# Attention pooling on eight cores: masks and constants shared by place, 32 rows turned instead of 24, six early pairs in six banks

## The edit

- Places are counted modulo 4 over the whole core: masks, row constants and place columns are held per block of four quads (4 blocks) instead of per group (7). The place of a quad no longer depends on where its group starts.
- The third load of constants is dropped; w2_row, place, less_high, less_middle and pick are in the second. row_at and group_of_row are gone: row constants come from 16 small matmuls of bias_of_place with w2_lin, in one step after the fourth quad, instead of two steps through VectorE.
- x_weights is written by 4 operations instead of 16, relu_weights by one on w2 and w2_lin.
- x comes in chunks of 1, 1, 2, 2, 2, 4, 4, 8, 8, 16 and 16 rows, x_tok in two halves of the rows, each in two pieces of the partitions.
- The first six pairs go to six banks (three of w_banks), so they wait for no relu; bias_of_rows comes after the third pair, no longer after the first.
- SPREAD_GROUPS is 2: 32 rows are spread and multiplied, 32 are turned. The orders of all engines behind group 1 are changed to fit.
- GpSimd scales a mask before it has the constant, and builds weights meanwhile.

```diff
-SPREAD_GROUPS = 3
+SPREAD_GROUPS = 2
+BLOCKS = QUADS // PLACES
+BLOCK_ROWS = PLACES * QUAD
-X_CHUNKS = [2, 2, 4, 4, 4, 8, 8, 16, 16]
+X_CHUNKS = [1, 1, 2, 2, 2, 4, 4, 8, 8, 16, 16]
+EARLY_PAIRS = 2 * H_BANKS
-SECOND = {"w1b": H, "b1": 1, "w2": 1, "a": 1, "b2": 1}
-THIRD = {"w2_row": H, "row_at": P, "group_of_row": GROUPS, "place_of_column": PLACES * USED, "place": PLACES,
-         "less_high": 1, "less_middle": 1, "pick": HALF * QUAD}
+SECOND = {"w1b": H, "b1": 1, "w2": 1, "a": 1, "b2": 1, "w2_row": H, "place": PLACES, "less_high": 1,
+          "less_middle": 1, "pick": BLOCK_ROWS}
...
+            return (w_banks[:, pair - H_BANKS, :] if H_BANKS <= pair < EARLY_PAIRS else h_bank[pair % H_BANKS])
...
-            sp.dma_start(x_tok[:, :, :, :], x_tok_in).then_inc(x_tok_loaded, 16)
+            for i in range(2):
+                rows = slice(i * TOK_SLOTS * QUAD, (i + 1) * TOK_SLOTS * QUAD)
+                for part in (slice(0, WHOLE), slice(WHOLE, PART_TOKENS)):
+                    sp.dma_start(x_tok[part, :, rows, :], x_tok_in[part, :, rows, :]).then_inc(x_tok_loaded[i], 16)
...
             pool.wait_ge(mask_loaded, 16)
+            mask_low_for(0)
+            build_w(POOL_QUADS[2])
             pool.wait_ge(const_ready, 1)
-            mask_for(0)
-            build_w(POOL_QUADS[2])
+            mask_add_for(0)
...
-            for k in range(GROUPS):
-                for r in range(GROUP_QUADS[k]):
-                    rows = slice(row_of(k, r, 0), row_of(k, r, QUAD - 1) + 1)
-                    own = x_weights[:, rows, :].rearrange("p n (q u) -> p n q u", u=PLACES)[:, :, :, r]
-                    done = nc.vector.tensor_scalar(own, of("cand")[:, rows].unsqueeze(2).to_broadcast([P, QUAD, PARTS]),
-                                                   wx[:, 1:2], wx[:, 0:1], ALU.mult, ALU.add)
-            done.then_inc(x_weights_ready, 1)
+            for j in range(BLOCKS):
+                block_x = x_weights[:, j * BLOCK_ROWS * USED:(j + 1) * BLOCK_ROWS * USED + PLACES]
+                own = block_x.rearrange("p (r s) -> p r s", s=QUAD * USED + 1)[:, :, 0:QUAD * USED].rearrange(
+                    "p r (g u) -> p r g u", u=USED)[:, :, :, 0:USED:PLACES]
+                block_cand = of("cand")[:, j * BLOCK_ROWS:(j + 1) * BLOCK_ROWS].rearrange("p (r g) -> p r g", g=QUAD)
+                nc.vector.tensor_scalar(own, block_cand.unsqueeze(3).to_broadcast([P, PLACES, QUAD, PARTS]),
+                                        wx[:, 1:2], wx[:, 0:1], ALU.mult, ALU.add).then_inc(x_weights_ready, 1)
+            dve.wait_ge(bias_ready, 1)
+            for part in range(PARTS):
+                nc.vector.tensor_copy(bias_of_place[:, :, :, part * PLACES:(part + 1) * PLACES],
+                                      bias[:, :].rearrange("p (j r g) -> p j g r", r=PLACES, g=QUAD)
+                                      ).then_inc(bias_placed, 1)
+            build_w(5)
             dve.wait_ge(const_summed, 1)
-            nc.vector.tensor_tensor(const_of_group[:, :], of("group_of_row"), const_ps.to_broadcast([P, GROUPS]),
-                                    ALU.mult).then_inc(const_grouped, 1)
-            build_w(5)
-            dve.wait_ge(row_const_summed, 1)
-            nc.vector.tensor_scalar(row_const[:, :], row_const_ps, of("b2"), None, ALU.add).then_inc(const_ready, 1)
-            nc.vector.tensor_copy(ones_at[:, :, :], of("place").unsqueeze(2).to_broadcast([P, PLACES, P])
-                                  ).then_inc(ones_set, 1)
+            nc.vector.tensor_scalar(row_const[:, :], const_ps, of("b2"), None, ALU.add).then_inc(const_ready, 1)
...
             mask_and_max(2)
-            cut(2)
             weighted_sums(3)
-            mask_and_max(3)
-            weighted_sums(4)
...
-            copy_turned(3)
-            mask_and_max(4)
+            mask_and_max(3)
+            copy_turned(2)
+            mask_and_max(4)
+            copy_turned(3)
+            mask_and_max(5)
+            scale_rows(2)
+            copy_turned(4)
             scale_rows(3)
-            mask_and_max(5)
-            copy_turned(4)
             mask_and_max(6)
+            copy_turned(5)
             scale_rows(4)
-            copy_turned(5)
             scale_rows(5)
...
-                    if pair >= H_BANKS:
+                    if pair >= EARLY_PAIRS + H_BANKS:
                         pe.wait_ge(relu_ready, pair - H_BANKS + 1)
+                    elif pair >= EARLY_PAIRS:
+                        pe.wait_ge(relu_ready, pair - EARLY_PAIRS + 1)
...
-                    if pair == 0:
+                    if pair == H_BANKS - 1:
                         bias_of_rows()
...
+            def constants_of_rows():
+                pe.wait_ge(bias_placed, PARTS)
+                pe.wait_ge(w2_scaled, 1)
+                for j in range(BLOCKS):
+                    for g in range(QUAD):
+                        done = nc.tensor.matmul(const_ps[QUADRANT * g:QUADRANT * g + USED, j:j + 1],
+                                                bias_of_place[:, j, g, :], w2_lin[:, :],
+                                                start=True, stop=True)
+                done.then_inc(const_summed, 1)
...
-                                                ones_at[at, start + r, :], weights[at], start=True, stop=True)
+                                                upper_halves(of("place"))[at, start + r:start + r + 1].to_broadcast(
+                                                    [USED, P]), weights[at], start=True, stop=True)
...
             relu_dots(3)
-            spread_half(4)
             hidden(13)
+            turn(2)
+            x_dots(4)
+            relu_dots(4)
             hidden(14)
             turn(3)
-            x_dots(4)
-            relu_dots(4)
-            turned_sums(3)
-            hidden(15)
             x_dots(5)
             relu_dots(5)
+            turned_sums(2)
+            hidden(15)
             turn(4)
+            turned_sums(3)
             x_dots(6)
             relu_dots(6)
+            turn(5)
             turned_sums(4)
-            turn(5)
             turned_sums(5)
             turn(6)
             turned_sums(6)
```

More of the change, by code:

```diff
@@ L33 @@
 PART_TOKENS = TOKENS // CHUNKS
+WHOLE = 96
+TOK_SLOTS = SLOTS // 2
 D_ONE = D + 1
@@ L85, in build @@
         second = sb("second", [P, SECOND_COLS])
-        third = sb("third", [P, THIRD_COLS])
         zeros = sb("zeros", [P, 2], bf16)
[L88 to L94, removed]
+        mask = sb("mask", [P, BLOCKS, TOKENS], u8)
+        mask_low = sb("mask_low", [P, BLOCKS, TOKENS])
+        mask_add = sb("mask_add", [P, BLOCKS, TOKENS])
+        bias = sb("bias", [P, ROWS])
+        bias_of_place = sb("bias_of_place", [P, BLOCKS, QUAD, USED])
+        x_weights = sb("x_weights", [P, ROWS * USED + PLACES])
+        relu_weights = sb("relu_weights", [P, PLACES * (USED + 1)])
+        w2_lin = sb("w2_lin", [P, 1])
         wx = sb("wx", [P, 2])
         wx_product = sb("wx_product", [P, 2, H])
-        const_of_group = sb("const_of_group", [P, GROUPS])
-        row_const = sb("row_const", [P, GROUPS])
-        ones_at = sb("ones_at", [P, PLACES, P], bf16)
+        row_const = sb("row_const", [P, BLOCKS])
         neg_score = sb("neg_score", [P, 2, TOKENS])
@@ L108, in build @@
         y = sb("y", [P, SPREAD_ROWS])
-        turned = sb("turned", [PART_TOKENS, 2, CHUNKS, HALF * QUAD])
+        turned = sb("turned", [PART_TOKENS, CHUNKS, TURNED_ROWS])
         inv_turned = sb("inv_turned", [P, SLOTS])
@@ L118, in build @@
         w_banks = ctx.enter_context(nc.psum_tensor("w_banks", [P, QUAD, 512], f32))
-        bias_ps, const_ps, row_const_ps = w_banks[:, 0, 0:ROWS], w_banks[:, 1, 0:1], w_banks[:, 2, 0:GROUPS]
         w1a_ps = w_banks[:, QUAD - 1, 0:H]
+        bias_ps, const_ps = s_bank[:, 256:256 + ROWS], s_bank[:, 320:320 + BLOCKS]
         def of(name):
-            for tile, at in ((first, FIRST_AT), (second, SECOND_AT), (third, THIRD_AT)):
+            for tile, at in ((first, FIRST_AT), (second, SECOND_AT)):
                 if name in at:
@@ L134, in row_of, with place_of, block_of, hidden_bank @@
             return (GROUP_START[k] + r) * QUAD + g
+        def place_of(k, r):
+            return (GROUP_START[k] + r) % PLACES
+        def block_of(k):
+            return GROUP_START[k] // PLACES
+        def hidden_bank(pair):
+            return (w_banks[:, pair - H_BANKS, :] if H_BANKS <= pair < EARLY_PAIRS else h_bank[pair % H_BANKS])
+        def dot_weights(row):
+            return x_weights[:, row * USED:(row + 1) * USED]
+        def relu_dot_weights(place):
+            return relu_weights[:, place * USED:(place + 1) * USED]
+        def slots_of(k):
+            return slice(GROUP_START[k] - SPREAD_QUADS, GROUP_START[k] - SPREAD_QUADS + GROUP_QUADS[k])
         def rows_of_half(k, start):
@@ L213, in build_w @@
                                         ALU.add).then_inc(pool_built, 1)
-            nc.gpsimd.memset(bias[:, ROWS:P], 0.0).then_inc(columns_zeroed, 1)
```

(110 more changed lines are left out.)

49 lines of the change are left out of this document (22 added, 27 removed).

## The program it belongs to

```python
def reference(transformer_out, candidate, mask, W1, b1, a, W2, b2):   # x: (512, 200, 128), W1: (384, 128)
    cand = broadcast(candidate[:, None, :])
    h = concat([x, cand, x * cand], -1) @ W1 + b1
    h = where(h >= 0, h, a * h)
    scores = where(mask, (h @ W2 + b2)[..., 0], -inf)                 # (512, 200)
    weights = softmax(scores, -1)
    return einsum('bt,btd->bd', weights, x)                           # (512, 128)
```

## Where the time went without the edit

| | |
|---|---|
| time, median of 3 runs | 61.98 us (61.55 to 62.0) |
| time of the profiled execution | 62.02 us |
| span of its slowest core (core 4) | 59.6 us |
| spans of the 8 cores | 55.8 to 59.6 us |
| PE busy | 50.1 us (84%) |
| DVE busy | 35.8 us (60%) |
| POOL busy | 30.7 us (52%) |
| ACT busy | 27.3 us (46%) |
| DMA | 9.72 MB, 163 GB/s on average |

### Profiler output for the unedited kernel

The page is one execution under the profiler, slowest core; times in us unless marked ns, Lnnn a source line. Parts: engine busy times, 40 slices in busy tenths (PEclk is TensorE's granted clock), DMA queues, the critical chain, the costliest instruction groups (busy, mean ns, idle before and its releaser), DMA issues.

```text
span 59.6 us, 1509 instructions; the slowest of 8 cores (55.8 to 59.6 us)
## 1 busy us (share of the span) xinstructions
PE 50.1 (84%) x552; PEld 36.9 (62%) x552; DVE 35.8 (60%) x169; ACT 27.3 (46%) x77; POOL 30.7 (52%) x43
## 2 busy tenths in 40 slices
PE   3999257499599998999999999965999999996720
PEld 1344237487576695976597586622999788684600
DVE  1009913999997265968754895999980134335330
ACT  0261083849571099593069409910466535640000
POOL 6009902960059998999989989988700000000000
PEclk9999999999999999999999999999656999999755
DMA  0697899999998999978665746543000000000000
GB/s 0 126 244 175 216 309 281 332 348 296 309 378 283 326 386 380 313 261 216 160 155 166 199 100 149 133 133 111 0 0 14 0 0 11 3 0 0 3 1 1
DMA packets 2164, 9.72 MB, mean 163 GB/s; under 512 B 378, under 2 KB 1162, under 8 KB 1802
## 3 DMA queue, kind: packets, MB, share of 16 engines
q1 hardware_dynamic: 1582, 9.06, 51.0%
q10 hardware_dynamic: 576, 0.58, 3.8%
HBM read 9.61 MB, written 0.03 MB: 162 GB/s over the span
## 4 chain that ended last, share of the span: by engine, by line
PE 49%; DVE 26%; DMA 14%; issue 3%; ACT 2%; ACTq 1%; DVEq 0%
PE h_bank L439 22%; DMA third<-third_in 14%; PE s_bank L463 8%; DVE x_weights L384 8%; PE s_bank L473 7%; PE w_banks L522 6%; DVE product L341 6%; DVE less L325 5%; DVE parts L328 3%; PE w_banks L493 2%; ACT exps L266 2%; DVE y_turned L359 1%; PE w_banks L505 1%; DVE neg_score L318 1%; DVE wx_product L375 1%
## 5 line engine op out<-in xcount | busy, mean ns | idle before, releaser
L439 PE MATMUL h_bank<-x,w_eff 128*128 128x200 f32 x128 | 26.8, 360 | 1.8 <-DMA x<-x_in 1.1
L439 PEld LDWEIGHTS h_bank<-x,w_eff 128*128 128x128 f32 x128 | 22.8, 201 | 4.8 <-issue 2.2
L253 ACT ACTIVATE relu<-h_bank,bias 128x200 f32<-128x200 f32 x64 | 22.2, 426 | 6.6 <-PE h_bank L439 6.4
L211 POOL TENSOR_TENSOR w_eff<-w_eff,first 128x512 f32<-128x512 f32 x10 | 12.8, 1278 | 0.8
L207 POOL TENSOR_TENSOR w_eff<-first 128x512 f32<-128x512 f32 x10 | 10.8, 1076 | 3.3 <-DMA first<-first_in 3.0
L341 DVE CUSTOM_DVE_ANT_0 product<-w_banks,x 128x200 f32<-128x200 f32 x40 | 11.6, 354 | 0.0
L463 PE MATMUL s_bank<-x,x_weights 128*12 128x200 f32 x120 | 6.2, 334 | 0.0
L306 DVE SCALAR_TENSOR_TENSOR w_eff<-first,w_banks 128x128 f32<-128x128 f32 x23 | 6.2, 341 | 0.0
L473 PE MATMUL s_bank<-relu,relu_weights 128*12 128x200 f32 x120 | 6.2, 332 | 0.0
L266 ACT ACTIVATE exps<-neg_score,neg_max 128x200 f32<-128x200 f32 x3 | 1.4, 462 | 8.0 <-DVE neg_max L318 8.0
L318 DVE CUSTOM_DVE_ANT_0 neg_score<-s_bank,mask_add 128x200 f32<-128x200 f32 x6 | 2.2, 364 | 4.8 <-PE s_bank L473 3.2
(11 more groups left out here) (44 smaller groups left out, 26.8 us busy)
## 6 DMA issues: line engine op xcount, KB each, us to landing
x<-x_in SPq DMA_DIRECT2D x2, 1600.0 KB, 21.0
x_tok<-x_tok_in SPq DMA_DIRECT2D x1, 2418.8 KB
x<-x_in SPq DMA_DIRECT2D x2, 800.0 KB, 13.4
x<-x_in SPq DMA_DIRECT2D x3, 400.0 KB, 9.6
x<-x_in SPq DMA_DIRECT2D x2, 200.0 KB, 4.4
mask<-mask_in ACTq DMA_DIRECT2D x1, 175.0 KB, 9.9
third<-third_in ACTq DMA_DIRECT2D x1, 162.5 KB, 8.2
first<-first_in ACTq DMA_DIRECT2D x1, 160.0 KB, 3.7
```

What stands on the lines that cost most here:

```text
L211: nc.gpsimd.tensor_tensor(w_eff[:, rows, :], w_eff[:, rows, :], of("w1a").unsqueeze(1).to_broadcast([P, QUAD, H]), ALU.add).then_inc(pool_ ...
L253: done = nc.scalar.activation(relu[:, row, :], h_bank[pair % H_BANKS][:, i * TOKENS:(i + 1) * TOKENS], ACT.Relu, bias=bias[:, row:row + 1])
L439: done = nc.tensor.matmul(h_bank[pair % H_BANKS][:, i * TOKENS:(i + 1) * TOKENS], w_eff[:, row, :], x[:, row, :], start=True, stop=True)
```

## Expected

Bound: loads and constants until about 16 us, then nearly all TensorE, except VectorE around 40 us. Terms: -0.8 - 0.8 - 1.7 + 0.9 - 0.3 - 0.4 = -3.1 us, from 61.98 to 58.9 us, range 57.2 to 61.2.

## On the chip

The kernel now needs 7.0% less time.

| | before | after |
|---|---|---|
| time, median | 61.92 us (61.55 to 62.0, 4 runs) | 58.55 us (57.65 to 59.69, 4 runs) |
| ratio | | 0.930 (0.927 to 0.933) |
| profiled execution | 62.02 us | 57.65 us |
| its slowest core's span | 59.6 us (core 4) | 55.9 us (core 7) |
| spans of the cores | 55.8 to 59.6 us | 54.1 to 55.9 us |

The ratio sets disturbed runs aside; the plain medians give 0.946. The experiments came in two later series. They are given as medians beside the median of the kernel before in the same series (62.34 us, from 61.33 to 63.26 in 7 runs, then 62.0 us, from 61.40 to 62.78 in 11 runs). Their times scatter by 1 to 2 us, so a difference of less than about 1 us between two of them is read from the traces and not from the times.

What follows compares the result with a forecast made beforehand.

Steps and rivals of the forecast that it cites:

- The front, up to the first score pass, gives 0.8 us.: Before the first score pass: four x-weight writes, no wait for a third load, six pairs free of relus; 0.8 us off.
- The estimate of at most 1.5 us for the 32 small matmul passes: Front, fifth quad: its 32 small passes cost at most what 32 score passes cost, mostly while x isn't there yet.
- Without the stall TensorE gets back 0.8 us.: Middle, near 40 us: TensorE was idle 0.86 us of that window; most of it comes back, 0.8 us.
- the half that is no longer spread: Middle: one half less to spread takes off about 0.3 us.
- The stall goes because group 2 leaves the path.: Middle: group 2's two cuts (1.48 and 1.09 us) and eight VectorE products, which fed the stall near 40 us, leave the path.
- the part of not becoming the next wait: Middle: GpSimd no longer waits for constants and builds weights earlier, so it shouldn't become the next wait; no size given.
- The clock's fall costs 1.7 us and goes with the stall.: Near 40 us: 16 passes took 4.58 us instead of 2.90; 1.7 us returns, unless the clock falls elsewhere (60.6 us).
- More turned rows cost 0.9 us: Two more quads of turned sums add 0.9 us on TensorE.
- the last exchange saves 0.4: Late: sums moved between scores shorten the last exchange of VectorE and TensorE by an estimated 0.4 us.
- The way to slower: One-row x chunks and a larger second load delay bias and relus over 1 us, ScalarE sets pace: 63.0 us; slower 0.08.
- its two terms without the clock: Middle: 0.8 us of idle time back without the stall, and about 0.3 us for one half less to spread.

## Review

### Why the prediction was right, and where its parts were not

The forecast was 58.9 us with a range of 57.2 to 61.2; the median is 58.55. **The main cause of the gain is that TensorE no longer stalls near 40 us**: from its first score pass to the quad of hidden layers after group 3 it needs 21.6 us (up to 22.6 in a second execution) instead of 23.6 to 24.4. With the stall goes the fall of the clock behind it, which cost the slowest core 1.7 us. Either part of the change removes most of the stall. With the late part alone (32 rows turned, a spread group less, the orders changed to fit) the kernel took 59.56 us beside 62.34 for the kernel before in the same series. With the early part alone (constants by place, loads, six early banks, GpSimd ahead) it took 59.15. The two together gave 58.85 beside 62.0 in another series. The gains don't add, as both take away the same wait.

For the slowest cores of the two profiled executions the sum is 0.0 in front, -2.8 in the middle (24.42 to 21.60 us), -0.9 from there to the end of the span (17.9 to 17.0 us) and -0.7 outside the span (2.4 to 1.75 us): -4.4 us, as measured (62.02 to 57.65). The medians differ by 3.4 us only: in the two slower runs of the kernel after (59.31 and 59.69 us) the slowest cores had a mean granted clock of 0.93 to 0.96, beside 0.97 in the profiled one. So it is in part luck that the median met the forecast within 0.4 us; the profiled pair moved 1.3 us more than forecast.

- *The front, up to the first score pass, gives 0.8 us.* About right for the median core of this pair (first score pass at 16.20 instead of 16.91 us), zero on the slowest: it waited 2.11 us for x, fell in clock, and eight passes took 2.76 us. Such an early fall stands in the trace of before too (core 7). Over all traces the gain is not established: the median core starts at 16.90 and 16.91 us in the two executions with the old front and at 15.97 to 17.08 in the six with the new one. The estimate of at most 1.5 us for the 32 small matmul passes was high: 0.37 us.
- *Without the stall TensorE gets back 0.8 us.* The failed step, a term too small. I took the idle time of TensorE from the window from 40 to 48 us, 0.86 us. The wait began before that window, at 39.5 us, and the spread passes, held back one by one by VectorE's products, were counted as busy while they trickled. It was 2.0 us, and the middle became 2.8 us shorter; the rest is the half that is no longer spread (0.3) and two shorter waits (0.5).
- *The stall goes because group 2 leaves the path.* It does (with the late part alone the stretch is 21.6 to 21.9 us on seven of eight cores), but that is not the only way, and I gave GpSimd only the part of not becoming the next wait. The cut, by which VectorE splits a group's exps into bf16 parts, is two operations. Group 2's, the third cut, took 1.48 and 1.09 us because GpSimd ran beside them. With the early part alone GpSimd ended at 34.6 to 36.3 us instead of 41.3 to 43.3, they took 0.43 each on seven of eight cores, and 0.3 us of waiting was left. With idle work put on GpSimd so that it ended at about 40 us again, they took 1.84 us together, and the stretch grew from 22.5 us to 24.0 to 24.5 on most cores: 1.0 us of it between group 3's scores and the next hidden layers, most of the rest in a wait for the second cut. In the three kernels that have a third cut, the time from group 3's scores to the next hidden layers is the cut's length less 0.33 to 0.36 us on 23 of 24 cores (cuts of 0.86 to 2.6 us).

  The traces show the form of this contention: before, the cut's operations ended at 37.92 and 39.05 us, each 0.23 us after a GpSimd operation had ended (37.69, 38.82). What counts is the GpSimd operation that runs when VectorE's begins. On core 1 of the kernel after, the first operation of the second cut began beside a short one, and took 0.43 us although a long one began meanwhile. The next began inside the long one and took 1.09, to 0.23 us past its end (30.72 us):

  ```profile
  29.13 0.43 POOL L227 TENSOR_SCALAR mask_add<-mask_low,row_const 128x200 f32<-128x200 f32 x1
  ...
  29.39 0.43 DVE L351 SCALAR_TENSOR_TENSOR less<-exps,second 128x201 f32<-128x201 bf16 x1 [0.63 <-ACT exps L293]
  29.53 1.19 POOL L232 TENSOR_TENSOR w_eff<-first 128x512 f32<-128x512 f32 x1
  29.86 1.09 DVE L354 SCALAR_TENSOR_TENSOR parts<-less,second 128x201 f32<-128x201 bf16 x1
  ```

  The Trainium skill, "SBUF — State Buffer", section "Who interferes with whom", says that VectorE and GpSimd share a port pair as an exclusive lock, and that a VectorE instruction with two SBUF inputs contends with a GpSimd instruction that reads SBUF. Both operations of the cut have two SBUF inputs, and the trace agrees: 1.09 to 1.48 us for one that begins while a long one of GpSimd runs, 0.43 with GpSimd done.
- *The clock's fall costs 1.7 us and goes with the stall.* Held for the slowest core: 16 passes took 4.58 us on three of eight cores before, 2.90 on the other five, and after no core fell there. With 2.0 us of idle time put back, five of eight cores fell at that place and the time was 61.70 us. Which core falls was not to be told from the wait: before, the time from group 3's scores to the next hidden layers was 2.20 to 2.24 us on the three that fell and 1.61 to 2.22 on the five that did not. With the idle GpSimd work it was 1.4 to 1.5 us, and no core fell. The levels on either side of such a fall are full and about half in the rows. The Trainium skill, "TensorE: Matmul & The Clock Gate", section "What's actually happening", has the same two, 2.4 and 1.2 GHz, and calls activity what releases the throttle; the traces agree in that the falls named here each follow a wait of TensorE.
- *More turned rows cost 0.9 us, the last exchange saves 0.4.* On cores at full clock the stretch from the quad after group 3 to the end of the last sum grew from 13.15 to 14.28 us, 1.1 us. The terms were the right size (0.88 us for 32 passes; from the last score pass to the last sum 3.6 us instead of 3.9); what I left out is another turn, 0.3 us (the small matmuls that bring a group's exps onto the token partitions), and, as far as the trace tells, pairs of quads that no longer run without a break between them.
- *The way to slower*, a later bias, did happen: the bias came at 11.44 us instead of 7.62. TensorE filled six banks meanwhile and did not wait for it on the slowest core (at most 0.33 us for a relu on another). The chunks of x that I suspected beside it made no difference that shows: with the old chunks the kernel took 59.10 us beside 62.34.

On the slowest cores of the profiled pair the misses offset each other only in part: the middle gave 1.7 us more than its two terms without the clock, the front gave 0.8 less, and the end gave 0.3 less (0.6 us more work, 0.4 of it back, as before fell in clock once more in its last sums). The prediction had no term for the time outside the span. It fell from 2.3 to 2.5 us with the kernel before to about 1.8 us, a gain of 0.6 us that has nothing to do with the stall. With the late part alone it was 2.0 to 2.45 in four runs, with all kernels that have the early part 1.7 to 1.85. No run separated a cause, which stays open.

Also not resolved by the times is what the late part adds to the early one. From the first score pass to the end of the span a core that nothing held up took 0.3 us less with the early part alone (38.3 us) than with both (38.6). But with the early part alone two of eight cores lost 2 us to slow cuts of the first two groups (40.5 and 40.7).

### What to carry to other kernels

Look at what runs on GpSimd while a VectorE operation with two SBUF inputs is on the critical path. With GpSimd done 8 us earlier and the operations still there, the stretch around the stall fell to 22.5 us on six of eight cores; with the operations taken away it fell to 21.6. Don't read a stall from busy time when small matmuls trickle through it; measure from the end of the last free-running group to the start of the next. And two remedies of one wait gain only once: run each alone before adding them.

### What the hardware showed that I had not expected

- An idle time of TensorE of 2.0 us was followed by the lower clock on five of eight cores of the same program and not on the other three; a trickle of small matmuls over 1.6 to 2.2 us by it on three of eight, and one over 1.4 to 1.5 us, in another kernel, on none. One such fall costs 1.6 to 1.7 us of a core's span.
- VectorE's lengthened operations read here each began inside one of GpSimd's and ended 0.23 us after it (37.54 and 37.77 us with the idle GpSimd work). One that began 0.14 us ahead of a GpSimd operation of 1.19 us took its usual 0.43.
- With the idle work on GpSimd, two cores of one die were granted 0.81 of the clock for about 6 us (24 to 30 us into the span, TensorE fully busy). None of the other seven profiled executions shows this level. The Trainium skill, "TensorE: Matmul & The Clock Gate", section "Seeing it yourself", tells of a limiter at 13/16 of the clock when three cores of a die are dense; the value agrees, but the section has the whole die at it, and here two of its four cores were; the other seven executions, with all eight cores as busy, ran without it.
- 32 fp32 passes of one column and twelve weight columns took 0.37 us; 32 of 200 columns and as many weight columns take 1.48.
